# The experts' gathers and norms moved into the state-space stage, and that stage's last product and norms moved into feature attention

## The diff under test

The experts' stage now ends when its results are stored. The gathers are issued by GpSimd at the start of the state-space stage, into the four state buffers that the scans fill later, and VectorE combines and normalises batch by batch there: batches 0 and 1 ahead of its first preparations, 2 and 3 behind them. TensorE waits for a batch's norm only before that batch's transposes; ScalarE takes the four square roots between its copies and activations of the first turn. The store of the stage's input to DRAM comes behind the last norm.

At the other end, the state-space stage ends with the last turn's gate. In it remain the input's sum for batches 0 and 1 and the final norm of batch 0. The rest moves into feature attention: the final norm of batch 1 (VectorE), affine, sum and norm of batch 2 (GpSimd, with VectorE's statistics), and for batch 3 the product (TensorE, at the end of batch 0's units), the copies with the moments, affine, sum and norm (at the end of batch 0 and during batch 1). Buffers that both stages use are allocated ahead of them, and the input is read back from DRAM in two halves. What is computed stays the same; the mean and variance of the last turn's norm are taken by VectorE's statistics instead of ScalarE's accumulated sums.

The diff, cut to its core:

```diff
 def moe_experts(nc, g, m):
@@ gpsimd
                 for e in es:
                     po.wait_ge(o_out[e], 32 * TURNS)
-                for i in range(NT):
-                    for k in range(2):
-                        nc.gpsimd.indirect_dma_start(out=y[:, k, i, :], out_offset=None, in_=outs, in_offset=idx(k, i)).then_inc(gathered[i // TPB], 16)
@@ scalar
-                for b in range(B):
-                    ln_scalar(nc, a, dve2, act2, b, ln)
@@ vector
-                for b in range(B):
-                    v.wait_ge(gathered[b], 32 * TPB)
...
-                    ln_vector(nc, v, m, dve2, act2, b, ln, x, x)

 def mamba(nc, g, m):
+        expert_y = [h[b][:, :, :, :].rearrange("p c s t -> p (c s t)").rearrange("p (k i n) -> p k i n", k=2, i=TPB) for b in range(B)]
@@ sync
-                sp.dma_start(stash, full(m.x)).then_inc(stashed, 16)
                 store_bc(0)
                 sp.wait_ge(bc_out, 16)
                 for k in range(NBC):
                     load_bc(k, 0)
+                sp.wait_ge(*dve2.at(f"lnout{B - 1}"))
+                sp.dma_start(stash, full(m.x)).then_inc(stashed, 16)
@@ gpsimd
                 s.then_inc(prepared, 1)
+                for i in range(NT):
+                    for k in range(2):
+                        nc.gpsimd.indirect_dma_start(out=expert_y[i // TPB][:, k, i % TPB, :], out_offset=None, in_=m.rows_out,
+                                                     in_offset=bass.IndirectOffsetOnAxis(ap=m.slot[:, k, i:i + 1], axis=0)).then_inc(gathered[i // TPB], 16)
...
-                centre(TURNS - 2, 0)
-                centre(TURNS - 2, 1)
-                weight(TURNS - 2)
-                offset(TURNS - 2)
@@ scalar
+                def root2(i, buffers):
+                    a.wait_ge(*dve2.at(f"lneps{i}"))
+                    av(buffers.sd[:, :], buffers.sd[:, :], ACT.Sqrt).then_inc(*act2(f"lnsqrt{i}"))
...
-                copy_x(0)
-                for c in ms:
-                    copy_u(0, c)
                 a.wait_ge(all_in, 32)
                 av(full(A), full(A), ACT.Exp).then_inc(prepared, 1)
-                for c in ms:
+                root2(0, ln)
+                copy_x(0)
+                copy_u(0, 0)
+                root2(1, ln)
+                for c in ms[1:]:
+                    copy_u(0, c)
+                silu_u(0, 0)
+                root2(2, ln)
+                for c in ms[1:]:
                     silu_u(0, c)
+                root2(3, ln)
                 copy_pr(0)
...
                 root(TURNS - 2)
-                ln_scalar(nc, a, dve2, act2, 0, fln[0])
-                residual(TURNS - 1)
-                moments(TURNS - 1)
-                root(TURNS - 1)
-                ln_scalar(nc, a, dve2, act2, 1, fln[1])
+                root2(B, fln)
@@ vector
+                def combine(b):
+                    v.wait_ge(gathered[b], 32 * TPB)
+                    for k in range(2):
+                        if k:
+                            v.wait_ge(*dve2.at(f"y1{b}"))
+                        for i in range(TPB):
+                            s = stt(row(b, i), expert_y[b][:, k, i, :], m.route_w[:, k, TPB * b + i:TPB * b + i + 1], row(b, i), ALU.mult, ALU.add)
+                        s.then_inc(*dve2(f"y{k + 1}{b}"))
+                    layer_norm(b, ln, lambda i: row(b, i))
+
+                combine(0)
+                combine(1)
...
+                combine(2)
+                combine(3)
                 clip(0)
                 first_rate()
...
                 inverse(TURNS - 2)
-                add_input(0)
+                add_input()
+                last_norm()
                 last_gate()
-                last_norm(0)
-                inverse(TURNS - 1)
-                last_affine()
-                add_input(1)
-                last_norm(1)
@@ tensor
                 def x_part(j):
                     if j == 0:
                         t.wait_ge(m.consts_in, m.n_consts)
-                    else:
+                    if j < B:
+                        t.wait_ge(*dve2.at(f"lnout{j}"))
+                    if j:
...
-                t.wait_ge(*act_.at("res", TURNS - 2))
-                out(TURNS - 1, acf.at("z3", TURNS - 1))

 def feature_attention(nc, g, m):
+        def statistics(v, turn, src):
+            ln_statistics(nc, v, m, dve_c, 0, lnc[turn], src, pre=f"s{turn}")
+
+        def root(a, turn):
+            a.wait_ge(*dve_c.at(f"s{turn}eps"))
+            nc.scalar.activation(lnc[turn].sd[:, :], lnc[turn].sd[:, :], ACT.Sqrt).then_inc(*act_c(f"sqrt{turn}"))
...
@@ gpsimd
+                centre(0, m.mamba_ln, 0)
+                centre(0, m.mamba_ln, 1)
+                weight(0)
+                offset(0)
+                add_input(0)
+                normalised(po, nc.gpsimd, 1, 2, pool_c)
...
+                        if b == 1 and u < 2:
+                            if u == 0:
+                                po.wait_ge(*act_c.at("copied"))
+                                po.wait_ge(*dve_c.at("rstd2"))
+                            centre(1, lnc[2], u)
+                        if b == 1 and u == 2:
+                            weight(1)
+                        if b == 1 and u == 3:
+                            offset(1)
+                        if b == 1 and u == 4:
+                            add_input(1)
@@ scalar
+                root(a, 0)
                 copy_x(0)
                 a.wait_ge(weights_in, n_loads)
                 a.wait_ge(*prepared.at("negated"))
                 projected(0)
+                root(a, 1)
...
+                        if b == 1 and u == 7:
+                            root(a, 3)
                     for u in us[-LAG:]:
                         at(u)
+                    if b == 0:
+                        a.wait_ge(*pe_u.at(f"at{UN - 1}", 0))
+                        for i in range(TPB):
+                            s = av(tile(3, i), bank[i // 2][:, (i % 2) * D:(i % 2 + 1) * D], ACT.Copy)
+                        s.then_inc(*act_c("copied"))
+                        root(a, 2)
@@ vector
+                statistics(v, 0, lambda i: tile(1, i))
+                inverse(v, 0)
+                normalised(v, nc.vector, 0, 1, dve_c)
                 values(0)
+                v.wait_ge(*pool_c.at("i0"))
+                statistics(v, 1, lambda i: tile(2, i))
                 key_blocks(0)
                 value_blocks(0)
+                inverse(v, 1)
                 weight_sums(nc, v, m)
...
+                        if b == 1 and u == 6:
+                            v.wait_ge(*pool_c.at("i1"))
+                            statistics(v, 3, lambda i: tile(3, i))
+                    if b == 1:
+                        inverse(v, 3)
+                        normalised(v, nc.vector, 3, 3, dve_c)
                     sums(UN - 1)
                     if b:
                         residual(b - 1)
                     if b == 0:
+                        v.wait_ge(*act_c.at("copied"))
+                        statistics(v, 2, lambda i: tile(3, i))
                         weight_rounding(nc, v, m)
+                        inverse(v, 2)
@@ tensor
+                def late_product(part):
+                    if part == 0:
+                        t.wait_ge(*act_h.at("qk", 1))
+                    for q in (2 * part, 2 * part + 1):
+                        yg = [m.yg0[:, 1, 0, :], m.yg0[:, 1, 1, :], m.yg1[:, 0, :], m.yg1[:, 1, :]]
+                        product(nc, bank[q // 2][:, (q % 2) * D:(q % 2 + 1) * D],
+                                    [(m.ident[:, :], tile(3, q))] + [(yg[c][:, q * P:(q + 1) * P], m.out_w[:, c, :]) for c in range(MC)])
...
                     for u in us[-LAG:]:
                         at(u)
+                        if b == 0 and u < UN - 1:
+                            late_product(u - (UN - LAG))
```

More of the change, by code:

```diff
@@ L1757, in moe_experts @@
         oe = [sb(f"me_oe{e}", [P, 3, D]) for e in range(NE)]
-        y = sb("me_y", [P, 2, NT, D])
-        ln = ln_buffers(sb, "me_ln", TPB)
         bank = [pb(f"me_p{i}", [P, 512]) for i in range(8)]
-        gathered = [sem(f"me_gathered{b}") for b in range(B)]
         x_in, o_out = ([sem(f"me_{n}{e}") for e in range(NE)] for n in ("x_in", "o_out"))
@@ L1794, in _ @@
                     po.wait_ge(o_out[e], 32 * TURNS)
[L1795 to L1797 removed]
             @block.scalar
             def _(a):
[L1801 removed]
+                begin(a, acx, act)
                 def copy_x(n):
@@ L1831, in _ @@
                     a.dma_start(outs[row0 + 2 * P:row0 + CAP, :], buf[0:CT[2][1], 2, :]).then_inc(o_out[n % NE], 16)
-                for b in range(B):
-                    ln_scalar(nc, a, dve2, act2, b, ln)
             @block.vector
             def _(v):
-                begin(v, dve, dve2)
+                begin(v, dve)
                 for n in ns:
@@ L1843, in _ @@
                         nc.vector.tensor_tensor(h[:, k, :], s1[:, k % 2, :], bank[3 + 2 * (k % 2)][:, 0:CAP], ALU.mult).then_inc(*dve(f"h{k}"))
```

(126 more changed lines are left out.)

14 lines of the change are left out of this document (3 added, 11 removed).

## The computation

```python
def _layernorm(x, axis=-1, eps=1e-05):
    m = jnp.mean(x, axis=axis, keepdims=True)
    v = jnp.var(x, axis=axis, keepdims=True)
    return (x - m) / jnp.sqrt(v + eps)

def _L0_ffn_ref(x, Wg, bg, W1, W2, W3):                 
    ...
    all_expert_output = out_flat[flat_idx]
    sel = jnp.take_along_axis(all_expert_output, top_i[:, :, None], axis=1)
    routing_w = jax.nn.softmax(top_v, axis=-1)
    y = (routing_w[:, :, None] * sel).sum(axis=1)
    return y.reshape(b, s, d)

def _L1_attn_ref(x, in_proj_w, conv_w, ..., out_proj_w, ln_w, ln_b):
    ...                                                 
        y = jnp.moveaxis(ys, 0, 1) + u * Dp
        y = y * jax.nn.silu(z)
        return y @ ow
    for i in range(in_proj_w.shape[0]):                 # 4 layers
        y = _mamba(x, in_proj_w[i], ..., out_proj_w[i])
        x = _layer_norm(y + x, ln_w[i], ln_b[i])
    return x

    x = _layernorm(x + _L0_ffn_ref(x, ...), axis=-1)    # experts
    x = _layernorm(x + _L1_attn_ref(x, ...), axis=-1)   # state space
    x = _layernorm(x + _L1_xattn_ref(ctx_1024, ctx_1024, x, ...), axis=-1)  # feature attention
```

## Baseline

| | |
|---|---|
| time, median of 3 runs | 3475.72 us (3474.01 to 3480.39) |
| time of the profiled execution | 3472.9 us |
| its span | 3470.9 us |
| TensorE busy | 2842.1 us (82%) |
| VectorE busy | 2724.5 us (78%) |
| GpSimd busy | 2094.4 us (60%) |
| ScalarE busy | 1949.7 us (56%) |
| mean granted TensorE clock | 0.905 of full speed |

### One profiled run, no edit

How to read it: one execution, slowest core, us unless ns; L and a number is a source line. 1 busy time by engine, 2 the same in 40 slices (tenths; PEclk the granted TensorE clock), 3 DMA queues, 4 the chain that set the end, 5 groups by cost and what they waited for, 6 DMA issues and landing times. The chain is left out here.

```text
span 3470.9 us, 49672 instructions
## 1 busy us (share of the span) xinstructions
PE 2842.1 (82%) x18383; PEld 1559.5 (45%) x18386; DVE 2724.5 (78%) x4601; ACT 1949.7 (56%) x3313; POOL 2094.4 (60%) x1175
## 2 busy tenths in 40 slices
PE   7868888576599378999999999999999999758633
PEld 3448777434477233444443444444443444234412
DVE  4667776665111349999999999999999999967598
ACT  2434443543111067777887788778877788425244
POOL 0026565222300328899999999999999999932100
PEclk9968888697799689999999999999999999979856
DMA  2000000101334324445444454444544444410000
GB/s 57 0 2 4 4 4 4 29 0 50 113 128 140 77 74 151 163 147 182 150 154 159 151 179 150 158 152 158 175 152 156 152 161 162 157 61 1 23 6 19
DMA packets 121629, 344.04 MB, mean 99 GB/s; under 512 B 15739, under 2 KB 46610, under 8 KB 120626
## 3 DMA queue, kind: packets, MB, share of 16 engines
q1 hardware_dynamic: 115506, 332.31, 28.2%
q0 software_dynamic: 3072, 6.00, 0.8%
q10 hardware_dynamic: 2816, 2.62, 0.2%
HBM read 328.61 MB, written 14.68 MB: 99 GB/s over the span
## 5 line engine op out<-in xcount | busy, mean ns | idle before, releaser
L2180 POOL TENSOR_TENSOR mb_h<-mb_h,mb_BC 128x1024 f32<-128x1024 f32 x512 | 1217.9, 2401 | 161.3 <-DVE mb_h L2472 161.3
L2472 DVE TENSOR_TENSOR_SCAN mb_h<-mb_dA,mb_bx 128x512 f32<-128x512 f32 x1024 | 1194.0, 1213 | 18.3 <-ACT mb_dA L2335 18.3
L2568 PE MATMUL mb_y<-mb_h,ident 128*128 128x512 f32 x2048 | 956.4, 609 | 110.9 <-POOL mb_h L2180 110.7
L2335 ACT ACTIVATE mb_dA<-mb_delta,mb_A 128x511 f32<-128x511 f32 x1024 | 659.3, 712 | 179.6 <-DVE mb_h L2472 176.2
L2568 PEld LDWEIGHTS mb_y<-mb_h,ident 128*128 128x128 f32 x2048 | 376.1, 191 | 653.8 <-issue 397.4
L2468 DVE TENSOR_TENSOR mb_bx<-mb_du,mb_BC 128x512 f32<-128x512 f32 x1024 | 658.7, 696 | 1.9 <-ACT mb_du L2279 1.9
L250 PE MATMUL mb_p<-mb_xT,mb_in_w 128*128 128x512 f32 x512 | 237.9, 609 | 16.4 <-ACT mb_sz L2239 13.8
L250 PE MATMUL mb_p<-mb_upad,mb_in_w 128*128 128x512 f32 x512 | 225.0, 592 | 0.8 <-ACT mb_upad L2227 0.8
L1843 DVE TENSOR_TENSOR me_h<-me_s,me_p 128x320 f32<-128x320 f32 x64 | 31.2, 488 | 221.0 <-ACT me_s L1820 221.0
L1797 POOL DMA_INDIRECT me_y<-expert_results,slot x32 | 30.7, 961 | 258.0 <-DMA expert_results<-me_oe 248.6
L763 POOL COPY rs_vs<-rw_v 128x256 f32<-128x256 f32 x16 | 9.5, 595 | 275.2 <-PEq L81 210.7
(11 more groups left out here) (452 smaller groups left out, 5470.6 us busy)
## 6 DMA issues: line engine op xcount, KB each, us to landing
mb_BC<-mamba_BC SPq DMA_DIRECT2D x256, 1024.0 KB, 5.2
me_W<-in_L_ffn_W SPq DMA_DIRECT2D x24, 1024.0 KB, 9.8
mb_in_w<-in_L_attn_in_proj_w SPq DMA_DIRECT2D x4, 1024.0 KB, 5.0
mb_in_w<-in_mamba_taps SPq DMA_DIRECT2D x4, 1024.0 KB, 7.6
expert_rows<-me_zero SPq DMA_DIRECT2D x1, 2560.0 KB, 10.6
x<-in_x SPq DMA_DIRECT2D x4, 512.0 KB, 5.1
me_xe<-expert_rows SPq DMA_DIRECT2D x8, 256.0 KB, 10.7
expert_results<-me_oe ACTq DMA_DIRECT2D x8, 256.0 KB, 7.6
```

Of the source, the lines that this page charges most:

```text
L2180: tt(hk, hk, buffer(k, it)[:, 1, :, :], ALU.mult).then_inc(*pos(f"hc_{k}{part}"))
L2335: i = av(dA[k % 2][:, c, s, 1:], delta[:, it % 2, mc, 1:], ACT.Exp, scale=A[:, MC * layer(it) + mc, n:n + 1])
L2472: nc.vector.tensor_tensor_scan(h[k % NBUF][:, c, s, :], dA[k % 2][:, c, s, :], bx[s][:, :], 0.0, ALU.mult, ALU.add).then_inc(*dvs(f"sc{s}_ ...
L2568: i = mm(ybank[c][:, :], m.ident[:, :], h[k % NBUF][:, c, s, :], start=False, stop=e == HALF - 1 and s == SU - 1)
```

## On the chip

Run time went down by 1.2%.

The changed kernel takes 3432.82 us (median of 4 runs, 3428.93 to 3436.76) against 3474.86 us before (4 runs): a ratio of 0.9878, with a 95% interval of 0.986 to 0.9895, so 42 us or 1.2% faster. The profiled execution's span is 3427.0 us against 3470.9. Busy times hardly move (TensorE 2839.5, VectorE 2725.0, ScalarE 1958.8 us; GpSimd, which takes over part of the norms and sums, 2114.0, about 20 more): much the same work is done, with less waiting.

The account below looks back on a forecast made before the run. The prediction took the kernel to be latency-bound where the change acts, engines waiting for one chain of gathers, norms and products. Head 32 plus tail 27 - 12 = 15 gives 47 us: 3475.7 - 47 = 3429 us, range 3416 to 3444.

Parts of the forecast that it names:

- the head of the change: State-space stage's start: first transposes need batch 0 alone, removing 33 us; 32 us gained after the roots.
- The end of the change: From the last gate into feature attention: 27 us leave the path, 12 return, so 15 us gained.
- ScalarE's four roots: State-space stage's start: square roots between ScalarE's copies give back 1 to 2 us, an estimate.
- Some 27 us leave the path behind the last gate: Between last gate and feature attention's transposes: product, affine, sum and norms leave this path, some 27 us.
- 12 us of them, 7 and 5: Inside feature attention: 12 of the 27 us return, in part in its queues.
- the 5: Feature attention's first two batches: VectorE's statistics and normalising, and GpSimd's affine between normalisations, cost 5 us, estimated.
- VectorE waits 7 us: Feature attention, before the weight rounding: VectorE waits for batch 3's moved product, its copies and one statistics set, 7 us.
- 7.6 were forecast: Feature attention: the 32 long matmuls of batch 3's moved product take about 7.6 us of TensorE.
- The kernel ends slower: Slow gathers lose the 32 us and feature attention's in-order queues return 27 and 10 more: 3486 us; slower, chance 0.02.

## Afterwards

### Why the prediction was right in its sum and too low in what comes back

The prediction had 3429 us and a range of 3416 to 3444; the changed kernel takes 3432.8. The sum held because the head of the change, two thirds of it, was right. The end of the change brought half of the 15 us that were forecast for it, a miss of 7 us that the range of 28 us took in. **The main cause of the gain** is the start of the state-space stage: TensorE's first transposes wait for the gathers and norm of one batch and not of four, and come 24.65 us behind the last expert's copy where they came 58.29 us behind it. With this start alone changed the kernel took 3440.9 us, a ratio to the kernel before of 0.9901 (0.9885 to 0.9918); with all four norms put ahead of the first transposes again, in the new place, the whole changed kernel took 3467.4 us.

- *The head brings 32 us, after ScalarE's four roots have given back 1 or 2: right.* The transposes moved by 33.6 us, and the first product on VectorE by 32.8 us (1265.87 - 1230.31, less the 2.74 us by which that trace's experts ended sooner), so 0.8 us were given back between the two, where the roots stand. Batches 1 to 3 were gathered and normalised under the first products, and the time from the first transposes to the last scan's end stayed at 1847.9 us.
- *Some 27 us leave the path behind the last gate: right.* From the gate to feature attention's transposes it takes 2.36 us and not 29.23.
- *12 us of them, 7 and 5, come back in feature attention: the step that failed.* 19.2 came back: 11.3 ahead of batch 1, 7.2 in it, 0.7 behind it. (A batch is counted from its first maximum to the next batch's; VectorE takes eight in each, one for every unit of scores.) The places were the ones named, but both terms were too small, and the 5 was an estimate without a row behind it.
  - *VectorE waits 7 us at the end of batch 0 for the product of batch 3 that was moved there (the late product), its copies and one set of statistics.* It waits 10.53 us, then takes 2.1 us for the statistics. The late product begins only behind the transposes of batch 0's sixth unit, which wait 4.17 us for GpSimd. TensorE's idle time there is not used for it, and VectorE is ready to wait at 3078.35, when the product has run for under 3 us (since 3075.61). Part of the product's first half ran at the lower clock: its first eight long matmuls took 3.57 us, the next three sets of eight 1.89 each, and the granted clock was 0.50 (1.2 GHz) from 3077.5 to 3079.5, shortly after that idle time. So the 32 long matmuls took 9.2 us where 7.6 were forecast, and the eight that add x to the product, left out of the forecast, 2.4 us. The last transposes and the copies follow the product. With VectorE's rounding of the feed-forward weights moved ahead of this wait, the wait fell to 4.65 us and the end came 6.5 us sooner (one execution), which shows that it was on the path.
  - *Another 5 us go to the first two batches' statistics and normalising and to GpSimd's affine.* Ahead of batch 0 the additions cost nothing: VectorE's wait for TensorE fell from 9.21 to 4.11 us, and the first maximum kept its distance from the transposes (21.4 and 21.5 us). Batch 1 alone lost 7.2: 2.0 from its first maximum to its fourth, 2.8 from there to the seventh, and 2.4 behind that. The middle part was not in the forecast. GpSimd's affine did not just take its turn between the normalisations, it slowed VectorE's key-block products (four products of the keys with a mask) from 3.3 to 6.7 us; with the affine cut to 8 columns they took 3.3 us, and batch 1 38.7 us instead of 42.3 (35.1 before). The first part is TensorE at the lower clock behind the long wait: with the rounding put ahead of that wait it ran at full clock there, and batch 1 took 40.1 us. In the last part the statistics, the root and the normalising of batch 3 lengthen VectorE's stretch from the seventh maximum to the last sum by 5.5 us, but 3.1 of these had been spent waiting for TensorE before.
- *The kernel ends slower if the gathers run so slowly under the head that its gain is lost, and feature attention gives back 10 us more than the 27: neither came.* The gathers' pace is the one of before (34.4 us from batch 0's rows to batch 3's, 34.3 before), and 19.2 us came back.

The end of the change is thus worth 26.9 - 19.2 = 7.7 us by the trace, and 8 to 9 us by the two kernels that had the gain of one end alone: the one with the head alone took 8.0 us more than the changed kernel, and the one that had lost the head's gain took 0.9974 of the time before, 9 us less.

### What to carry to other kernels

Where a stage begins by the batch and the one ahead of it ends by the batch, ask what the first instruction of the next stage needs: handing over one batch and not all four took 34 us off a wait of 58, with the same work done. When a serial end is pushed into a stage that is already busy, price each moved piece in the queue that receives it: the position in the in-order queue decides (a wait in front of 5 us of ready work cost 6.5 us), and so does what runs beside it. Before giving GpSimd a wide elementwise operation, look which of VectorE's instructions will run at the same time, and whether these read two operands from SBUF.

### What the runs showed of the hardware

- VectorE's slowdown beside GpSimd depends on where its operands lie. In feature attention's batch 1, with GpSimd's operations of 128x1024 beside them, the key-block products of 128x512, with both inputs in SBUF, went from a median of 0.68 us to as much as 2.83 us for one, while the subtractions of the same shape with an input in PSUM kept 691 ns and VectorE's reductions with a single SBUF input 676 ns. GpSimd paid as well: its addition of the stage's input beside the key-block products took 2.79 us instead of 2.34. With VectorE's weight rounding moved ahead of its long wait, GpSimd paid nothing (2.34 us), and the four key-block products took 7.16 us instead of 6.72. The Trainium skill (SBUF — State Buffer, "SBUF: two separate sides") says that VectorE and GpSimd share a pair of ports under an exclusive lock, which VectorE needs for operations in a two-port mode or, against a GpSimd operation that reads SBUF, with two SBUF inputs, and that the loser waits for the whole instruction. These rows agree: the product of 2.83 us is 2.15 us longer than alone, and it starts at about 3117.8, when GpSimd's addition (3117.25 to 3120.04) has 2.2 us left.
- One long wait cost twice. VectorE's 10.5 us at the end of feature attention's batch 0 and the weight rounding behind it left TensorE idle for 5.68 us, and a window of 6 us from there ran at a granted clock of 0.50, the lower of two levels (1.2 GHz); with the rounding put ahead of the wait there were 0.97 us of idle time in its place, the clock was 1.00 (2.4 GHz), and the next ten matmuls took 3.3 us and not 6.0. The last idle stretch alone does not tell the clock, though: later in batch 1, behind 2.01 us of idle time, sixteen matmuls took 3.72 us at 1.00 in the kernel before, and 5.41 us at a mean of 0.67 in the kernel with GpSimd's affine cut.
